# Splitting the first group of layer-norm statistics, and a new order of work in the last attention

## The diff under test

The first group of statistics, four tiles, becomes two groups of two tiles, each with its own aggregation and its own power; the normalization of a tile waits for its own group. In the last attention VectorE takes the sums of heads 1 and 2 around hidden value 1 in another order, and the eight lower halves of the probabilities come ahead of the logits and of hidden value 2. TensorE's groups of heads go in the order 2, 3, 0, 1 instead of 0, 2, 3, 1; TensorE no longer waits for hidden value 2 ahead of all groups but ahead of group 0, and makes two small matmuls where that wait stood. The output projection of tile i uses the bank of the i-th group in that order.

```diff
-        ATTEND_LAST = (0, 2, 3, 1)
+        ATTEND_LAST = (2, 3, 0, 1)
...
+        def out_bank(b, i):
+
+            return mm_bank[ATTEND_LAST[i] if isinstance(b, int) and b == B - 1 else i]
...
-        LN1_GROUPS = ((0, PER), (PER, 2 * PER), (2 * PER, NT))
+        LN1_GROUPS = ((0, 2), (2, PER), (PER, 2 * PER), (2 * PER, NT))
...
             power1(0)
+            power1(1)
...
             def first_norm():
 
-                dve.wait_ge(ln1_power, 1)
                 for i in range(PER):
+                    dve.wait_ge(ln1_power, 1 + i // 2)
                     V.tensor_scalar(xn1[:, i * D:(i + 1) * D], x_tile(i), ln1[:, i, 0:1], ln1[:, i, 2:3],
...
-            dve.wait_ge(ld_x0[0], 16)
-            statistics1(range(2))
-            dve.wait_ge(ld_x0[1], 16)
-            statistics1(range(2, PER))
-            aggregate1(0)
+            for n in range(2):
+                dve.wait_ge(ld_x0[n], 16)
+                statistics1(range(2 * n, 2 * n + 2))
+                aggregate1(n)
             own_block()
             first_norm()
...
                 turn_lo(b, "x2", 3)
+                head_sum(b, 1)
                 hidden(f, 1)
-                head_sum(b, 1)
+                head_sum(b, 2)
                 turn_lo(b, "g", 0)
-                head_sum(b, 2)
-                hidden(f, 2)
                 head_sum(b, 3)
-                router_logits(f)
                 for i in range(PER):
                     probabilities_lo(b, i)
+                router_logits(f)
+                hidden(f, 2)
                 hidden(f, 3)
...
-                        last = nc.tensor.matmul(mm_bank[i][:, :], aTv[:, u, g, i * P:(i + 1) * P], woutv[:, v, g, :],
+                        last = nc.tensor.matmul(out_bank(b, i)[:, :], aTv[:, u, g, i * P:(i + 1) * P], woutv[:, v, g, :],
...
-                pe.wait_ge(g_ready, 4 * f + 3)
+                keep_clock(2, mm_bank[2])
                 split_done(b, "p", 2 * PER - 1)
                 for g in ATTEND_LAST:
                     if g == 3:
                         pe.wait_ge(lg_out, f + 1)
-                    if g == 1:
-                        pe.wait_ge(g_ready, 4 * f + 4)
+                    if g < 2:
+                        pe.wait_ge(g_ready, 4 * f + 3 + g)
                     attend(b, g).then_inc(a_mm, 1)
```

More of the change, by code:

```diff
@@ L627, in iteration @@
                 if prev is None:
-                    power1(2)
+                    power1(3)
                 else:
@@ L653, in last_iteration @@
                 scatter_pairs(prev, (1,))
-            power1(1)
+            power1(2)
             softmax_mask(0)
@@ L1129, in make_x1 @@
                 dve.wait_ge(y_mm, t + 1)
-                V.scalar_tensor_tensor(out=x_tile(t), in0=mm_bank[i][:, :], scalar=gl[:, 0:1], in1=x_tile(t),
+                V.scalar_tensor_tensor(out=x_tile(t), in0=out_bank(b, i)[:, :], scalar=gl[:, 0:1], in1=x_tile(t),
                                        op0=ALU.mult, op1=ALU.add).then_inc(x1_ready, 1)
@@ L1558, in iteration @@
                 if prev is None:
-                    aggregate1(2)
+                    aggregate1(3)
                 for g in range(NG):
@@ L1571, in iteration @@
                 if prev is None:
-                    bias1(2)
+                    bias1(3)
                 head_max(b + 1, 1)
@@ L1592, in _ @@
             statistics1(range(PER + 2, 2 * PER))
-            aggregate1(1)
+            aggregate1(2)
             project_lo(0, 1)
-            bias1(1)
+            bias1(2)
             keys_lo()
```

## What the kernel has to compute

```python
x = x + tanh(g_xattn[0]) * xattn(layernorm(x), ctx, Wq, Wkv_expand, Wout)
x = x + tanh(g_ffn[0]) * ffn(layernorm(x), gate_w, w1, w2, w3, ws1, ws2, ws3)

# xattn, x (4, 512, 512), ctx (4, 64, 128), 16 heads of 32
scores = einsum('bhqd,bhkd->bhqk', qh, kh) / sqrt(32)
attn = softmax(where(causal, scores, finfo.min))
out = einsum('bhqk,bhkd->bhqd', attn, vh) @ Wout.T

# ffn: 8 experts of 256, the best 2 for each token, and one shared expert
weights, idx = top_k(softmax(xf @ gate_w.T), 2)
y = sum over the 2 of weights * (silu(xf @ w1[e].T) * (xf @ w3[e].T)) @ w2[e].T
z = (silu(xf @ ws1.T) * (xf @ ws3.T)) @ ws2.T
```

## Baseline

| What | Value |
|---|---|
| Time, median of 3 | 449.25 us (447.59 to 449.43) |
| The profiled execution's own time | 452.13 us |
| Its span in the trace | 450.4 us |
| TensorE busy | 414.9 us (92%) |
| VectorE busy | 306.4 us (68%) |
| ScalarE busy | 239.3 us (53%) |
| GpSimd busy | 229.6 us (51%) |
| TensorE on the chain that ended last | 61% |
| VectorE on that chain | 19% |

### Profiler output for the unedited kernel

How to read it: one execution, slowest core, us unless ns; L and a number is a source line. 1 busy time by engine, 2 the same in 40 slices (tenths; PEclk the granted TensorE clock), 3 DMA queues, 4 the chain that set the end, 5 groups by cost and what they waited for, 6 DMA issues and landing times.

```text
span 450.4 us, 8467 instructions
## 1 busy us (share of the span) xinstructions
PE 414.9 (92%) x2833; PEld 231.2 (51%) x2834; DVE 306.4 (68%) x663; ACT 239.3 (53%) x432; POOL 229.6 (51%) x206
## 2 busy tenths in 40 slices
PE   7989788999999999998987899999999999999980
PEld 7565445545546554464543455555555555555540
DVE  5989998888688876897869889844444444444430
ACT  2797784676647766855323448734344343434330
POOL 4019435636266762679343217565554646565422
PEclk9999999999999999998998999999999999999997
DMA  8940001706006075084343789575766666666543
GB/s 301 418 169 2 1 12 59 235 3 233 3 1 234 1 262 185 1 304 149 110 143 109 214 285 260 98 138 99 136 106 126 102 130 103 106 126 120 92 62 47
DMA packets 20769, 59.52 MB, mean 132 GB/s; under 512 B 3521, under 2 KB 3521, under 8 KB 20354
## 3 DMA queue, kind: packets, MB, share of 16 engines
q0 software_dynamic: 9504, 20.55, 25.4%
q1 hardware_dynamic: 11234, 38.56, 24.2%
HBM read 35.93 MB, written 23.17 MB: 131 GB/s over the span
## 4 chain that ended last, share of the span: by engine, by line
PE 61%; DVE 19%; POOL 7%; ACT 6%; issue 4%; another core or an unknown queue 1%; DMA 1%; POOLq 0%; DVEq 0%; ACTq 0%
PE bank L1671 46%; PE bank L1676 9%; DVE arena L1062 4%; POOL arena L590 3%; PE bank L1813 3%; POOL GT L615 2%; ACT arena L705 2%; DVE mv L1098 2%; DVE mx L1183 2%; ACT arena L753 1%; DVE xn L1152 1%; POOL ln L557 1%; PE bank L1824 1%; PE bank L1801 1%; DVE arena L1061 1%
## 5 line engine op out<-in xcount | busy, mean ns | idle before, releaser
L1671 PE MATMUL bank<-arena,GT 128*128 x468 | 107.4, 379 | 0.0
L689 POOL DMA_INDIRECT out<-rows,entry x39 | 62.7, 1609 | 65.9 <-issue 33.3
L1671 PE MATMUL bank<-arena,gT 128*128 (+1 forms) x336 | 80.2, 375 | 2.5 <-DVE x_sb L1282 1.3
L1671 PEld LDWEIGHTS bank<-arena,GT 128*128 128x128 f16 x468 | 45.8, 98 | 46.5
L705 ACT ACTIVATE arena<-bank 128x512 f16<-128x512 f32 (+1 forms) x88 | 48.5, 587 | 25.5 <-PE bank L1671 11.4
L666 POOL DMA_INDIRECT rows<-xrows,entry x39 | 38.9, 998 | 33.1 <-DVE entry L1462 11.3
L1062 DVE SCALAR_TENSOR_TENSOR arena<-bank,arena 128x512 f16<-128x512 f32 (+1 forms) x72 | 44.7, 663 | 12.4 <-ACT arena L705 7.5
L1671 PEld LDWEIGHTS bank<-arena,gT 128*128 128x128 f16 x336 | 32.5, 98 | 38.6 <-issue 3.2
L1061 DVE TENSOR_TENSOR gT<-bank,gT 128x256 f16<-128x256 f32 x55 | 23.0, 420 | 42.7 <-ACT gT L705 42.7
L1036 ACT ACTIVATE rows<-bank,weight 128x512 f32<-128x512 f32 x38 | 26.1, 687 | 38.0 <-PE bank L1671 38.0
L1627 DVE SCALAR_TENSOR_TENSOR uu<-th,bank 128x256 f32<-128x256 f32 x39 | 16.4, 421 | 43.4 <-ACT th L1003 42.8
(11 more groups left out here) (177 smaller groups left out, 675.2 us busy)
## 6 DMA issues: line engine op xcount, KB each, us to landing
x_sb<-in_experts SPq DMA_DIRECT2D x9, 768.0 KB, 6.1
rows<-in_experts SPq DMA_DIRECT2D x6, 768.0 KB, 6.3
xrows<-xn SPq DMA_DIRECT2D x16, 256.0 KB
out<-x_sb SPq DMA_DIRECT2D x16, 256.0 KB
image<-GT SPq DMA_DIRECT2D x5, 768.0 KB, 4.2
arena<-image SPq DMA_DIRECT2D x10, 384.0 KB, 4.0
x_sb<-in_x SPq DMA_DIRECT2D x1, 2048.0 KB, 16.8
x_sb<-in_x SPq DMA_DIRECT2D x2, 512.0 KB, 4.0
```

Of the source, the lines that this page charges most:

```text
L689: nc.gpsimd.indirect_dma_start(out=out, out_offset=bass.IndirectOffsetOnAxis(ap=entry[:, 1, j:j + 1], axis=0), in_=Y[:, j % RING, :], in_o ...
L1671: last = nc.tensor.matmul(dst, a, b, start=n == 0, stop=n == len(steps) - 1)
```

## Measured

The edit hardly moved the run time (-0.27%).

| | Before | After |
|---|---|---|
| Median of 20 executions each | 448.33 us (447.38 to 450.63) | 447.06 us (446.55 to 448.48) |
| Ratio, 95% interval | | 0.9973 (0.996 to 0.9986) |
| Profiled execution's own time, and span | 452.13 us, 450.4 us | 446.82 us, 445.1 us |
| Start of the first normalization | 8.95 us | 8.48 us |
| Start of the last attention's matmuls with the values | 208.88 us | 208.19 us |

A forecast was written before the change was run, and what follows sets the result against it. VectorE was taken to set the pace at the start; in the last attention TensorE waited for the lower halves, then ran partly at low clock. 449.25 - 0.3 - 0.3 - 0.8 = 447.85 us, range 446.2 to 449.6 us.

The forecast's parts named there:

- The start, 0.3 us: First layer norm: two groups remove VectorE's 0.85 us idle for GpSimd's power, less added aggregation, scale and gaps; 0.3 us left.
- The earlier end of the lower halves, 0.3 us: Last attention: VectorE's last lower half of the probabilities ends at about 208.5 instead of 208.73 us; counted as 0.3 us.
- That logits and two hidden values behind the lower halves hold nothing up: Last attention: they run on VectorE beside groups 2 and 3; groups 0 and 1 find them nearly done.
- The clock, 0.8 us: Last attention's 48 matmuls: if TensorE's clock holds, about 1.6 us reach the output projection; held about even, counted 0.8 us.

## Review

### Why the prediction was right, and where it was not

The kernel is faster for two reasons. One gain is in every execution: the fastest group of the 20 executions went from 447.49 to 446.82 us, 0.67 us, of which the split layer norm alone gave 0.45 us and the new order of the last attention alone 0.12 us; what is left is within the spread of these times. The other gain is paid by chance: in the last attention TensorE's granted clock fell in about a quarter of the executions of the kernel before, at 1.7 us each, and the changed kernel, whose two small matmuls fill a part of the wait there, shows no sign of that. The means of the 20 executions, 448.47 and 447.33 us, differ by 1.14 us, and 0.67 us with a quarter of 1.7 us make 1.10 us. The 1.27 us between the medians is near this by luck, since the median of the kernel before fell into the gap between two groups.

**The sum.** The prediction took 1.4 us off 449.25 us and gave 447.85 us, with 446.2 to 449.6 us as its range and "within 0.5%" as the likeliest outcome. Measured were 447.06 us and -0.27%. The direction and the range held, and so did "within 0.5%". But the base, 449.25 us, was the median of three executions, two of them in an upper group, and over 20 executions the kernel before took 448.33 us. From there the same 1.4 us give 446.93 us. The base, 0.92 us too high, was off by more than any term of the change. Of the terms, the start was put too low and the clock too high, and the two errors offset each other in part: that 1.4 us came so close to the 1.27 us is luck.

**The start, 0.3 us.** The mechanism was right: VectorE had idled 0.85 us for GpSimd, and in the trace after it does not. The size was off. The second aggregation and scale were put at 0.55 us of VectorE's time with the gaps around them; counted from the first statistics, the normalization came 4.52 us later before (4.43 to 8.95 us) and 3.97 us later after (4.51 to 8.48 us), so they cost 0.30 us. The reason is in the two timelines, before:

```profile
4.43 2.54 DVE L1098 BATCH_NORM_STATS2 mv<-x_sb 128x6 f32<-128x512 f32 x4 [4.43 <-DMA x_sb<-in_x]
7.12 0.38 DVE L1105 BATCH_NORM_AGGREGATE ln<-mv 128x2 f32<-128x6 f32 x4
...
7.86 1.05 POOL L557 TENSOR_TENSOR ln<-ln,minus_half 128x4 f32<-128x4 f32 x1 [2.58 <-DVE ln L1109]
```

and after:

```profile
4.51 1.29 DVE L1103 BATCH_NORM_STATS2 mv<-x_sb 128x6 f32<-128x512 f32 x2 [4.51 <-DMA x_sb<-in_x]
5.94 0.25 DVE L1110 BATCH_NORM_AGGREGATE ln<-mv 128x2 f32<-128x6 f32 x2
...
6.55 0.73 POOL L561 TENSOR_TENSOR ln<-ln,minus_half 128x2 f32<-128x2 f32 x1 [1.28 <-DVE ln L1114]
7.72 0.25 DVE L1110 BATCH_NORM_AGGREGATE ln<-mv 128x2 f32<-128x6 f32 x2
```

An aggregation of two tiles takes 0.25 us where the one of four had taken 0.38 us, so the second one adds 0.12 us only, and with the second scale's 0.17 us that makes about the 0.30 us. The gain there is 0.55 us; 0.45 us was timed with this part alone.

**The earlier end of the lower halves, 0.3 us.** It was said that VectorE could begin 0.9 us sooner and that ScalarE's upper halves, back to back behind a hidden product that doesn't move, would take most of it. The trace shows just that: VectorE's lower halves began at 202.36 us and then waited 0.87 us for ScalarE. Counted from the first statistics, the attention began 0.26 us sooner with this part alone, near the 0.3 us that was forecast; the fastest group moved by 0.12 us with it.

**That logits and two hidden values behind the lower halves hold nothing up** was right too: at full clock the 48 matmuls took 2.77 us with the new order and 2.77 us with the old one.

**The clock, 0.8 us, is the step that failed in its form.** The prediction read 4.46 us for the 48 matmuls and a granted clock of 0.88 in one trace and took it for the kernel before's usual state: the only question left was whether the change would lift it, at even odds for 1.6 us. In fact a fall there was an event that the kernel before has in about a quarter of its executions. The old wait of 1.83 us was followed by 2.77 us in one trace and by 4.46 us in another of the same last attention. With the first attention's waits filled by small matmuls, so that this other place with falls was out of the way, 6 of 24 executions without small matmuls in the last attention were 1.7 us slower (2 of 12 with the old order, 4 of 12 with the new one), and 0 of 12 with the two small matmuls. So the change took away the falls there as far as 12 executions can show, more than the even odds that it was given, but of a cost of about 0.43 us on average (a quarter of 1.7 us) and not of 1.6 us. In place of the 0.8 us that were counted it gave about 0.4 us: the odds were put too low and the cost too high.

**What kept the clock up, the small matmuls or the order.** Most likely the two small matmuls: without them, everything else kept and the first attention's waits filled, 4 of 12 executions were in the slow group, with them none of 12, both timed side by side on one chip; the order alone did not help, since with the old order it was 2 of 12. These falls are counted by their times; one of them was traced, in the kernel before. They cost nothing that can be seen, since the fastest group is the same with and without them (446.64 and 446.65 us). With samples of 12 this is likely but not final: four slow executions on 24 would all lie on that side by chance in 4.7% of cases.

**What stayed.** The changed kernel still has an upper group, 6 of 20. It comes, as far as is shown, from the first attention, where TensorE waits 1.32, 0.58 and 1.73 us within 6.6 us: with those waits filled, all 12 executions took 446.47 to 447.19 us. With the router's wait filled instead, 4 of 12 stayed up. No trace caught the first attention itself at the lower clock; that it falls there is concluded from the group's disappearance.

The Trainium skill, "TensorE: Matmul & The Clock Gate", Part 1 ("What's actually happening"), says that the array's clock has two levels only, 1.2 and 2.4 GHz, and that the gate does not start anew with the kernel, so that one kernel shows it at different points from execution to execution. The traces agree with the first, with a granted clock of 1.00 ahead of the slow matmuls and 0.52 in a stretch of them; the second fits the groups of times about 1.7 us apart, but that it is their cause is not shown by any run here.

### What to carry to other kernels

Before a cost is read out of one trace, the times of all executions are looked at sorted: two groups with nothing between them can mean, as here, that a cost is paid by chance, and its worth is its size times its share, while a median of a few executions only says which group happened to win. Where TensorE waits 1 to 2 us for a vector chain, one or two small matmuls in that wait are worth a try and cost nothing that could be seen here as long as they end before it does; ten of them took 2.40 us in a wait of 1.83 us and moved the attention by 0.43 us. Splitting a group so that the next engine can begin on its first half paid here because the split group's fixed cost (0.30 us) was smaller than the idle time that it removed (0.85 us).

### What the runs showed of the hardware

- The idle time ahead of a piece of work does not decide alone whether the clock falls: the same last attention, behind the same 1.83 us of waiting, ran at a granted clock of 1.00 (2.77 us) in one execution and at 0.88 over 14 us (4.46 us) in another, so partly at the lower of the two levels, 1.2 GHz. Over 0.5 us within such slow matmuls the granted clock was 0.52.
- Two small float32 matmuls, 0.61 us in a wait of 1.9 us, went with 0 falls of 12 where 4 of 12 fell without them.
- A small float32 matmul of 128 x 128 takes 0.24 us in a row of others (2.40 us for ten), since each shows as two instructions of 0.12 us.
- GpSimd's power on 128 x 2 values took 0.73 and 0.81 us and on 128 x 4 values 1.05 us in the two starts, and VectorE's aggregation 0.25 us for two tiles and 0.38 us for four.
- The input reached VectorE 4.31 to 4.75 us after the start in the eleven traces, and the last attention moves along with it (counted from there it began within 0.05 us of the same time in kernels with the same start and the same last attention), so parts of two traces are compared by times counted from there.
- One execution of the kernel before had ScalarE standing still for 3.76 us, 2.8 of them with its input made; no other trace showed it, and its cause is open. The clock fell behind it: TensorE waited 2.54 us, and twelve matmuls took 4.18 us instead of 2.75 us.
